# Issuing the per-unit load of cached values from ScalarE's queue instead of SyncE's

**Profiler page.** The page is one execution under the profiler, slowest core; times in us unless marked ns, Lnnn a source line. Parts: engine busy times, 40 slices in busy tenths (PEclk is TensorE's granted clock), DMA queues, the critical chain, the costliest instruction groups (busy, mean ns, idle before and its releaser), DMA issues.

```text
span 1300.7 us, 22734 instructions
## 1 busy us (share of the span) xinstructions
PE 1210.0 (93%) x6848; PEld 1040.6 (80%) x6848; DVE 1016.5 (78%) x2042; ACT 824.9 (63%) x2233; POOL 561.6 (43%) x688
## 2 busy tenths in 40 slices
PE   3995628999999999999999999999999999999997
PEld 1884418888888888888888888888888888888875
DVE  2999517778888888888888888888888888887775
ACT  3121217777777777777777777777777777766663
POOL 3932245444444444444444444444444444433330
PEclk9997759999999999999999999999999999999998
DMA  8587737773333333333333333333333333323310
GB/s 232 154 277 249 227 105 204 221 186 97 96 85 89 95 102 103 102 102 102 102 97 98 93 88 87 98 102 102 102 102 102 102 98 97 90 70 76 94 49 25
DMA packets 211352, 152.88 MB, mean 118 GB/s; under 512 B 139357, under 2 KB 180334, under 8 KB 209190
## 3 DMA queue, kind: packets, MB, share of 16 engines
q1 hardware_dynamic: 208902, 136.36, 37.9%
q0 software_dynamic: 2080, 14.87, 3.7%
q10 hardware_dynamic: 256, 0.26, 0.1%
HBM read 145.15 MB, written 39.86 MB: 142 GB/s over the span
## 4 chain that ended last, share of the span: by engine, by line
PE 78%; DVE 2%; DMA 2%; SPq 2%; issue 1%; ACT 1%; POOL 0%; ACTq 0%; DVEq 0%
PE pt L1120 10%; PE po L1054 6%; PE py L1054 5%; PE py L1055 5%; PE py L1056 5%; PE sc L1054 5%; PE sc L1055 5%; PE sc L1056 5%; PE po L1055 4%; PE po L1056 4%; PE pq L1054 4%; PE pq L1056 4%; PE pq L1055 4%; PE pkv L1054 2%; PE pkv L1056 2%; PE pkv L1055 2%
## 5 line engine op out<-in xcount | busy, mean ns | idle before, releaser
L939 ACT ACTIVATE ph<-pt 128x512 fp32r<-128x512 f32 x320 | 189.9, 594 | 116.6 <-PE py L1056 81.5
L1179 DVE TENSOR_TENSOR pl<-pt,ph 128x512 fp32r<-128x512 f32 x320 | 218.6, 683 | 44.4 <-ACT ph L939 43.8
L1258 DVE SCALAR_TENSOR_TENSOR acc<-po,inv_total,acc 128x512 f32<-128x512 f32 x256 | 191.1, 747 | 8.3 <-PE po L1056 6.8
L1054 PE MATMUL sc<-kh,qh 128*128 128x320 f32 x512 | 163.9, 320 | 1.2 <-DVE mx L1188 1.2
L1055 PE MATMUL sc<-kl,qh 128*128 128x320 f32 x512 | 158.7, 310 | 0.0
L1056 PE MATMUL sc<-kh,ql 128*128 128x320 f32 x512 | 158.2, 309 | 0.0
L885 POOL TENSOR_SCALAR k_mean<-sums 128x1 f32<-128x1 f32 x64 | 12.3, 192 | 329.1 <-ACT squares L954 329.1
L1188 DVE CUSTOM_DVE_ANT_0 probs<-sc,mask_u 128x640 f32<-128x640 f32 x128 | 104.7, 818 | 55.5 <-PE sc L1056 55.5
L1188 DVE CUSTOM_DVE_ANT_0 w_first<-sc,mask_u 128x640 f32<-128x640 f32 x128 | 104.8, 818 | 54.1 <-PE sc L1056 54.1
L1054 PE MATMUL po<-w_split,oh 128*128 128x512 f32 x256 | 114.5, 447 | 10.4 <-DVE ol L1179 7.6
L917 POOL TENSOR_TENSOR vl<-v_raw,vh 128x512 fp32r<-128x512 f32 x64 | 82.8, 1293 | 93.0 <-ACT vh L939 93.0
(11 more groups left out here) (174 smaller groups left out, 3383.4 us busy)
## 6 DMA issues: line engine op xcount, KB each, us to landing
x_unit<-x_parts SPq DMA_DIRECT2D x64, 512.0 KB, 3.6
kv_batch<-in_pages SPq DMA_DIRECT2D x72, 256.0 KB, 3.3
w_raw_u<-in_w_units SPq DMA_DIRECT2D x56, 320.0 KB, 4.2
mask_u<-mask_rows SPq DMA_DIRECT2D x64, 256.0 KB, 3.2
k_raw<-kv_batch SPq DMA_DIRECT2D x64, 256.0 KB, 5.3
v_raw<-kv_batch SPq DMA_DIRECT2D x64, 256.0 KB, 4.7
kv_batch<-in_pages POOLq DMA_DIRECT2D x56, 256.0 KB, 4.2
x_parts<-parts SPq DMA_DIRECT2D x8, 512.0 KB, 7.5
```

Of the source, the lines that this page charges most:

```text
L939: return act.activation(dst, src, ACT.Copy, **kw)
L1054: pe.matmul(bank, hi, mhi, start=first, stop=False)
L1179: return dve.tensor_tensor(dst, src, hi, ALU.subtract)
L1258: dve.scalar_tensor_tensor(out=acc[:, u % B, :], in0=po[:, :], scalar=inv_total[:, u % 2, h:h + 1], in1=acc[:, u % B, :], op0=ALU.mult, op ...
```

**Starting point.**

- median of 3 runs: 1305.29 us (1302.57 to 1311.22)
- the profiled execution: 1302.43 us, span 1300.7 us
- PE busy: 1210.0 us, 93% of the span
- DVE (VectorE) busy: 1016.5 us, 78%
- ACT busy: 824.9 us, 63%
- POOL busy: 561.6 us, 43%
- share of PE in the chain that ended last: 78%
- `vh` starts in two neighbouring periods of the middle: 703.79 and 720.75 us
- PE busy in the stretch 700 to 717 us: 17.00 us of 17.00

**Reference program.**

```python
q = rope(rmsnorm(x @ Wq.T)); k = rope(rmsnorm(x @ Wk.T)); v = x @ Wv.T
k_all = concat([k_cache[block_table], k]); v_all = concat([v_cache[block_table], v])
scores = where(valid, q @ k_all.T * SCALE, -1e30)
out = x + (softmax(scores) @ v_all) @ Wo.T
```

**Patch.** The values of unit j+1 are issued by ACT in period j, behind the softmax of its third head, and no longer by SyncE in its iteration j+1. The waits on the page copies, which SyncE's program order covered, are repeated on ACT for the units that need them. What is loaded, and into which buffer, stays.

```diff
@@ SyncE
-            def v_load(u):
-                if there(u):
-                    wait(sp, "v_lo", u)
-                    load_values(sp, u, kv_batch, v_raw).then_inc(S["ld_v"], 16)
...
             for j in range(-2, PERIODS):
-                v_load(j)
                 k_load(j + 1)
                 mask_load(j + 1)
@@ ScalarE
+            def v_load(u):
+                if there(u):
+                    if u == 0:
+                        act.wait_ge(sent["pages_sp"], 16 * GATHER_SP)
+                        act.wait_ge(sent["pages_pool"], 16 * (EARLY - GATHER_SP))
+                    if u == 6:
+                        act.wait_ge(sent["pages_late0"], 16 * NPP)
+                    if u == 7:
+                        act.wait_ge(sent["pages_late1"], 16 * NPP)
+                    wait(act, "v_lo", u)
+                    load_values(act, u, kv_batch, v_raw).then_inc(S["ld_v"], 16)
...
                 p_high(j - 1, 3)
                 softmax(j, 2)
+                v_load(j + 1)
                 q_high(j + 1)
                 p_high(j - 1, 4)
                 softmax(j, 3)
```

**After the run.**

| | before | after |
|---|---|---|
| median of 20 runs | 1311.51 us (1302.25 to 1317.22) | 1298.54 us (1294.62 to 1308.45) |
| the profiled execution | 1302.43 us, span 1300.7 | 1306.55 us, span 1304.9 |
| PE busy | 1210.0 us | 1210.7 us |

What follows compares the result with a forecast made beforehand. PE was taken to bound the middle of attention, so the gain comes at the ends: 1.7 us early plus 4 late, less about 0.7 for the first unit, some 5 us. Forecast 1299.5 us, range 1295 to 1304.5.

Steps and rivals of the forecast that it cites:

- ahead of use: Mid-attention: load issued where the third softmax ends, some 5.9 us before values are read, landing a microsecond or more early.
- The late term: Last units, values behind stores: about 4 us gained of the 5.7 us PE's output projection waits for `ol`.
- The early term: Early units, values behind page copies: 1.7 us gained, PE's output projection's wait for `ol`.
- The first unit's later load: First unit: values issued later than before, behind the squares of the first queries; about 0.7 us taken off the gain.
- The middle: Middle of attention: PE busy for all of a 17 us stretch, so the middle stays as it is.
- The price of a late load: All 64 periods: `oh` has no slack against PE, so 0.3 us late in each costs 19 us.
- The way to a slower kernel: Load regularly late or its issue holding ACT: 19 us less the 5 gained, about 1319 us; slower by over 1% 0.06.

**Why the prediction was right in sum, and where a step was off.**

The prediction was that the middle of attention would not change, that the gain would come at both ends, where the load of values stood behind page copies early and behind stores late, and that it would be about 5 us. The mean time fell by 0.65% (0.36% to 0.94%), and the traced stretch from the first `vh` (ScalarE's rounding of a unit's values, their first use) to the end by 5.85 us, from 1100.23 to 1094.38. So the places and the size of the gain were right. That the median of 1298.54 us lies within 1 us of the forecast 1299.5 is partly luck: the forecast started from 3 runs of the kernel before with a median of 1305.29 us, 20 runs gave 1311.51, and the medians fell by 13 us.

**The main cause** of the 5.85 us is the order of issue. SyncE's queue issues in program order and waits in it, so the load of values went out behind the store of a batch element, which waits for VectorE's last addition, and behind eight page copies, which took it 10 us to issue. From ScalarE's queue it goes out 7.2 us ahead of use (5.9 us were forecast, from the end of a softmax; the issue went out as that softmax's last exponential began, and cost ScalarE no time that the trace shows). ScalarE's waits for values fell from 5.3 to 0.7 us in the early periods and from 7.9 us to none in the last ones; the stretch from the first `vh` to the eighth fell by 2.46 us and that of the last five periods by 3.92 us. With only units 32 to 63 moved, the last five periods alone became faster (83.14 us against 87.07), and with only units 0 to 31 moved, the first seven alone (109.73 against 112.68).

**The late term was sized right**: about 4 us forecast, 3.92 measured. It needs no second queue: with the load left on SyncE's queue and only moved ahead of the store, the last five periods took 83.43 us.

**The early term was too small**: 1.7 us forecast from the idle time of PE ahead of its output matmuls, 2.46 measured. The weight loads of the same matmuls waited longer for the same operand, 3.1 us before and 0.6 us after; these 2.5 us would have been the better measure, though no run shows that they are the gain. Here the second queue is what helps: with the load moved ahead of the page copies on SyncE's own queue, the first seven periods took 113.32 us, no less than before, because the weights then landed late (ScalarE waited 10.6 us for them).

**The first unit's later load** was to cost 0.7 us; by an estimate from two other runs it cost about 0.5. It was issued 1.8 us later against the first keys (10.60 us behind them, 8.78 before), and ScalarE waited 0.25 us for it. From the first keys to the first `vh` the profiled execution after took 15.83 us against 14.29, but 1.17 of these 1.54 us were already there at the first `qh`, ahead of any use of values, where TensorE's granted clock, after some 33 to 35 us without matmuls in both kernels, stayed near the lower level for longer (0.50 and 0.54 from 198.5 to 202.5 us, where the same stretch before had 0.67 and 1.00). With only units 0 to 31 moved, where the clock rose about as early as before (0.77 in these 4 us against 0.83), the stretch took 14.78 us, 0.49 more than before; with only units 32 to 63 moved, so that the first values came from SyncE's queue as before but the clock stayed low (0.54), it took 15.37 us, 0.46 less than after.

**The middle** did not stay exactly as it was: 51 periods took 866.41 us instead of 865.85. The half microsecond comes with a period of 17.15 us in each eight. With only units 32 to 63 moved no such period is there, though half of the loads go out from ScalarE's queue; the cause was not sought.

**The price of a late load was the step that failed.** Behind `vh`, ScalarE makes `oh`, the high part of an attention result, and VectorE then `ol`, the low part, which PE's output matmuls need. The way to a slower kernel was priced with `oh` having no slack against PE, so that 0.3 us of lateness in each of 64 periods would cost 19 us. When the load was issued just ahead of use, so late that ScalarE waited 0.97 us in each period of the middle, a period grew by 0.14 us only. In the timeline before, `oh` was done 0.96 us ahead of `ol`, and what held `ol` was VectorE's own addition `kr`. The slack lasts for about one microsecond: where the same kernel waited 2.6 to 3.0 us, in four of the last five periods, they became 10.9 us longer in all. An estimate from these numbers gives 7.3 us for what the four waits (11.1 us in all) exceed 0.96 us each, and 3 to 4 us for TensorE's clock, which was granted at 0.96 in the mean over these 94.04 us, partly at the lower of its levels, where the kernel after had 1.00.

**What stays open**: the 20 runs give about 8.5 us, the traced stretches 5.85. The interval (4.7 to 12.3 us) holds both, and the code ahead of attention, which is the same in both kernels, is no part of the traced stretch. There the executions differ by more than the change is worth: in six traced ones, of the two kernels and four variants, the first keys were issued at 186.0 to 186.2 us in three and at 194.7 to 196.4 us in three. Why they do was not sought; how many of the 20 runs fall each way moves the mean and, more so, the median.

**What to carry to other kernels.**

In a queue that issues in program order, look for the load that stands behind an instruction with a late condition (a store, a copy in chunks): the chain of waits shows it as a queue step just ahead of a load's landing. Try the order on the same queue first; a second queue is worth it where every place in the first one puts some other load behind the slow instruction. And before pricing a delay, look in the timeline at what the waiting instruction really started on: an engine's own previous instruction may hold it longer than the operand that one suspects.

**What the runs showed of the hardware.**

VectorE's addition `kr`, 128x128 fp32 of two operands in SBUF, took 1.04 us (1040 to 1049 ns, all 50 from 300 to 1150 us) where GpSimd's `vl` ran beside it, and 0.29 us (291 to 294 ns) in all 50 periods of the kernel that loads the values late, in which `vl` began behind it. That is 0.75 us on VectorE for a matter of order alone. The Trainium skill, page "SBUF — State Buffer", section "Who interferes with whom", says that VectorE's `tensor_tensor` with both inputs in SBUF contends with GpSimd's reads and that issue order decides who blocks; the trace of the kernel before agrees, as `vl` began ahead of `kr` (704.49 against 704.90 us) and `kr` ended 0.16 us behind `vl` (705.94 against 705.78 us).

A DMA issued from ScalarE's queue cost ScalarE nothing that the trace shows: it went out at the start of an exponential that ran until the softmax ended, and the wait ahead of `qh` stayed 0.20 us. The Trainium skill, page "DMA: Bandwidth & Descriptors", section "Issuing engines are not separate DMA queues", says that starting DMAs on several engines saves only the time to issue them, since all run on the same 16 DMA engines. Early the trace agrees, as what was saved is the time behind other issues, about 10 us for eight page copies. Late it was not the time to issue: the store took 0.34 us to issue, and what held the load was the store's wait for VectorE's last addition, which order on the same queue avoided as well (83.43 us for the last five periods, 83.15 with the second queue); here the measurement decides. The median landing of the values, 2.7 us instead of 4.7, comes from the moment of issue and not from the queue: with the load left on SyncE's queue but issued earlier it was 2.7 us too.
